# Sixteen-head attentions: scores in row groups, reads in column groups, the mask moved to VectorE

## The edit

In the function for the 16-head attentions:

- The spread tile is 128 x 4 x 128 instead of 128 x 16 x 128: quarter c uses the 32 rows 32c to 32c+31 alone. The four score matmuls of a block take 32 rows each, write four banks, and are issued in two pairs.
- The mask matmul is gone. Queries are scaled by -1/sqrt(8), the mask is +1e30 in place of -1e30, and VectorE runs one tensor_tensor_reduce for each head (128 x 128): it adds the mask, writes the sum to the tile of weights and takes the row minimum. The separate maximum and subtraction are gone. ScalarE takes the exponential for each head (128 x 128) with scale -1 and the minimum as its bias.
- In the read the values (128 x 32, zero-padded from 9 columns) are stationary and the weights (128 x 128) moving; head h of a quarter writes the rows 32h to 32h+31 of one bank. ScalarE copies this bank (128 x 512), TensorE turns it back with four transposes, and VectorE normalises from there.
- The copy of the turned weights moves from ScalarE to VectorE; they have one bank instead of two, four buffers instead of three. The weights have eight buffers instead of four.
- The order of the programs changes: VectorE works one block ahead on the scores, and the read runs two quarters behind the turning.

```diff
@@ -1150,30 +1150,31 @@
         rows = {n: v for n, v in (("v", bv), ("o", bo)) if v is not None}
         bcol = {n: st.sb(f"b{n}", [128, 1]) for n in columns}
         brow = {n: st.sb(f"b{n}", [128, D]) for n in rows}
-        hmask = st.sb("hmask", [128, H])
+        hmask = st.sb("hmask", [128, Q])
         qt, kt = ([st.sb(f"{n}{i}", [128, GT]) for i in range(2)] for n in ("qt", "kt"))
         low = None if softmax else st.sb("low", [128, 2, GT])
-        spread = [st.sb(f"spread{i}", [128, H, T]) for i in range(2)]
-        v1 = [st.sb(f"v1{i}", [128, GB, H, HD + 1]) for i in range(2)]
-        prob = [st.sb(f"prob{i}", [128, Q, T]) for i in range(4)]
-        turned = [st.sb(f"turned{i}", [128, Q, T]) for i in range(3)] if softmax else prob
-        top = st.sb("top", [128, 2, Q])
-        rec, o, ot = st.sb("rec", [128, 2, H]), st.sb("o", [128, 2, D]), [st.sb(f"ot{i}", [128, GT]) for i in range(2)]
+        spread = [st.sb(f"spread{i}", [128, Q, T]) for i in range(2)]
+        v1 = [st.sb(f"v1{i}", [128, GB, H, 32]) for i in range(2)]
+        prob = [st.sb(f"prob{i}", [128, Q, T]) for i in range(2 * Q)]
+        turned = [st.sb(f"turned{i}", [128, Q, T]) for i in range(4)] if softmax else prob
+        top = st.sb("top", [128, 2 * Q, Q])
+        rec, o, low_o, ot = st.sb("rec", [128, 2, H]), st.sb("o", [128, 2, D]), st.sb("read_t", [128, GT]), [st.sb(f"ot{i}", [128, GT]) for i in range(2)]
         neg = st.sb("neg", [128, NB if mode == "masked" else 1, T])
         mask_in = st.sb("mask_in", [128, NB, T], I32) if mode == "masked" else None
         S = {n: st.sem(n) for n in (
             "loaded", "cleared", "row_loaded", "mask_loaded", "masked", "bias_scaled", "ones_set", "q_made", "k_made", "v_made",
             "q_low", "k_low", "q_exp", "k_exp", "q_kept", "k_kept", "v_kept", "spread", "scores", "max_taken", "shifted",
-            "weights", "turned", "turned_kept", "read", "normed", "o_turned", "o_kept", "out_made", "added")}
+            "weights", "turned", "turned_kept", "read", "read_kept", "read_turned", "normed", "o_turned", "o_kept", "out_made", "added")}
         dchain = Chain(st.sem("dve_order"))
         V, A_, P_, E_ = nc.vector, nc.scalar, nc.gpsimd, nc.tensor
         ps = m.ps
         n_load = 16 * (4 + len(columns) + 1)
         n_rows = 16 * len(rows)
-        score = lambda k: ps[:, k % 3, :].rearrange("p (h t) -> p h t", t=T)
-        tp = lambda k: ps[:, 3 + k % 2, :].rearrange("p (h t) -> p h t", t=T)
-        read = lambda n: ps[:, 5 + n % 2, 0:H * (HD + 1)].rearrange("p (h d) -> p h d", d=HD + 1)
-        otp = lambda n: ps[:, 5 + n % 2, 256:256 + T]
+        score = lambda k: ps[:, k % Q, :].rearrange("p (h t) -> p h t", t=T)
+        tp = ps[:, 4, :].rearrange("p (h t) -> p h t", t=T)
+        read_t = ps[:, 5, :]
+        read = ps[:, 6, :].rearrange("p (h d) -> p h d", d=32)
+        otp = ps[:, 6, 0:T]
         big = ps[:, 7, :]
         with nc.Block() as block:
             @block.sync
...
@@ -1199,10 +1200,10 @@
                     g, j = n // GB, n % GB
                     pool.wait_ge(S["k_kept"] if softmax else S["q_kept"], g + 1)
                     if n >= 2:
-                        pool.wait_ge(S["scores"], Q * (n - 1))
+                        pool.wait_ge(S["scores"], 2 * (n - 1))
                     side = kt[g % 2] if softmax else qt[g % 2]
-                    P_.tensor_tensor(spread[n % 2][:], over(side[:, j * T:(j + 1) * T].unsqueeze(1), 128, H, T),
-                                     over(hmask[:].unsqueeze(2), 128, H, T), ALU.mult).then_inc(S["spread"], 1)
+                    P_.tensor_tensor(spread[n % 2][:], over(side[:, j * T:(j + 1) * T].unsqueeze(1), 128, Q, T),
+                                     over(hmask[:].unsqueeze(2), 128, Q, T), ALU.mult).then_inc(S["spread"], 1)
 
             @block.tensor
...
@@ -1236,29 +1237,25 @@
                             ins = E_.matmul(big[:, c], m.ones[:, 0:T], brow["o"][:], start=False, stop=True)
                     ins.then_inc(S["out_made"], 1)
 
-                def scores(k):
-                    n, c = k // Q, k % Q
+                def scores(n, half):
                     g, j = n // GB, n % GB
-                    if c == 0:
-                        pe.wait_ge(S["spread"], n + 1)
-                        pe.wait_ge(S["q_kept"], g + 1)
-                        pe.wait_ge(S["k_kept"], g + 1)
-                    if k >= 3:
-                        pe.wait_ge(S["shifted"], k - 2)
+                    pe.wait_ge(S["spread"], n + 1)
+                    pe.wait_ge(S["q_kept"], g + 1)
+                    pe.wait_ge(S["k_kept"], g + 1)
+                    if n >= 1:
+                        pe.wait_ge(S["max_taken"] if softmax else S["shifted"], Q * (n - 1) + 2 * half + 2)
                     side = qt[g % 2] if softmax else kt[g % 2]
-                    ins = E_.matmul(ps[:, k % 3, :], side[:, j * T:(j + 1) * T], spread[n % 2][:, Q * c:Q * (c + 1), :],
-                                    start=True, stop=not softmax)
-                    if softmax:
-                        mask = neg[:, n:n + 1, :] if mode == "masked" else neg[:]
-                        ins = E_.matmul(ps[:, k % 3, :], m.ident[:], over(mask, 128, Q, T), start=False, stop=True)
+                    for c in (2 * half, 2 * half + 1):
+                        rows_ = slice(32 * c, 32 * (c + 1))
+                        ins = E_.matmul(ps[:, c, :], side[rows_, j * T:(j + 1) * T], spread[n % 2][rows_], start=True, stop=True)
                     ins.then_inc(S["scores"], 1)
 
                 def turn(k):
                     pe.wait_ge(S["weights"], k + 1)
-                    if k >= 2:
-                        pe.wait_ge(S["turned_kept"], k - 1)
+                    if k >= 1:
+                        pe.wait_ge(S["turned_kept"], k)
                     for h in range(Q):
-                        ins = E_.transpose(tp(k)[:, h, :], prob[k % 4][:, h, :], m.ident[:])
+                        ins = E_.transpose(tp[:, h, :], prob[k % (2 * Q)][:, h, :], m.ident[:])
                     ins.then_inc(S["turned"], 1)
 
                 def read_out(k):
@@ -1266,17 +1263,25 @@
                     pe.wait_ge(S["turned_kept"] if softmax else S["shifted"], k + 1)
                     if c == 0:
                         pe.wait_ge(S["v_kept"], n // GB + 1)
-                        if n >= 2:
-                            pe.wait_ge(S["o_kept"], n - 1)
-                    weights = turned[k % 3] if softmax else prob[k % 4]
+                        if n >= 1:
+                            pe.wait_ge(S["read_kept"], n)
+                    weights = turned[k % 4] if softmax else prob[k % (2 * Q)]
                     for h in range(Q):
-                        ins = E_.matmul(read(n)[:, Q * c + h, :], weights[:, h, :], v1[n // GB % 2][:, n % GB, Q * c + h, :],
-                                        start=True, stop=True)
+                        ins = E_.matmul(read_t[32 * h:32 * (h + 1), c * T:(c + 1) * T], v1[n // GB % 2][:, n % GB, Q * c + h, :],
+                                        weights[:, h, :], start=True, stop=True)
                     ins.then_inc(S["read"], 1)
+
+                def read_turn(n):
+                    pe.wait_ge(S["read_kept"], n + 1)
+                    if n >= 1:
+                        pe.wait_ge(S["o_kept"], n)
+                    for c in range(Q):
+                        ins = E_.transpose(ps[:, 6, c * T:(c + 1) * T], low_o[:, c * T:(c + 1) * T], m.ident[:])
+                    ins.then_inc(S["read_turned"], 1)
 
                 def o_turn(n):
                     pe.wait_ge(S["normed"], n + 1)
-                    E_.transpose(otp(n), o[:, n % 2, :], m.ident[:]).then_inc(S["o_turned"], 1)
+                    E_.transpose(otp, o[:, n % 2, :], m.ident[:]).then_inc(S["o_turned"], 1)
 
                 pe.wait_ge(S["loaded"], n_load)
                 q_project(0)
...
-                    if k + 2 < UNITS:
-                        scores(k + 2)
-                    if softmax and k < UNITS:
-                        turn(k)
-                    if 1 <= k <= UNITS:
-                        read_out(k - 1)
-                    if k % 4 == 2 and k >= 6:
-                        o_turn((k - 6) // 4)
-                    g, r = k // 16, k % 16
-                    if r == 3 and g >= 1:
-                        out_project(g - 1)
-                    if r == 5 and g + 1 < NG:
-                        q_project(g + 1)
-                    if r == 7 and g + 1 < NG:
-                        k_project(g + 1)
-                    if r == 9 and g + 1 < NG:
-                        v_project(g + 1)
+                for half in range(4):
+                    scores(half // 2, half % 2)
+                for n in range(NB + 3):
+                    g, j = n // GB, n % GB
+                    for c in range(Q):
+                        k = Q * n + c
+                        if softmax and k < UNITS:
```

(174 more changed lines are left out.)

1 line of the change is left out of this document (removed).

## The computation

```python
# masked (l1x) and causal (l3h) attention, per sequence
q, k, v = x @ Wq + bq, keys @ Wk + bk, keys @ Wv + bv        # split into 16 heads of 8
att = einsum("bhqd,bhkd->bhqk", q, k) / 8 ** 0.5
att = softmax(where(mask, att, -big), axis=-1)
y = einsum("bhqk,bhkd->bhqd", att, v) @ Wo + bo
# linear attention (l3a): q, k = elu(q) + 1, elu(k) + 1
y_t = (sum over s <= t of (q_t . k_s) v_s) / (sum over s <= t of q_t . k_s + 1e-6)
```

## Baseline

| | |
|---|---|
| time, median of 3 runs | 6593.83 us (6585.35 to 6599.23) |
| profiled execution | 6589.43 us, span 6587.6 us |
| mean granted clock of TensorE, whole span | 0.815 |
| TensorE matmuls busy | 4798.3 us (73%) |
| TensorE weight loads busy | 3772.7 us (57%) |
| VectorE busy | 3560.2 us (54%) |
| ScalarE busy | 1976.1 us (30%) |
| GpSimd busy | 880.4 us (13%) |

### Profiler output for the unedited kernel

One profiled execution on the slowest core, in us unless ns is written; L12 is line 12 of the kernel. 1 busy time (PEld: TensorE's weight loads), 2 busy tenths in 40 slices (PEclk: granted clock), 3 DMA queues, 4 the chain that ended last, 5 costly groups with the idle time before them and its releaser, 6 DMA issues. The chain is left out here.

```text
span 6587.6 us, 81755 instructions
## 1 busy us (share of the span) xinstructions
PE 4798.3 (73%) x31688; PEld 3772.7 (57%) x31688; DVE 3560.2 (54%) x5761; ACT 1976.1 (30%) x4088; POOL 880.4 (13%) x493
## 2 busy tenths in 40 slices
PE   5612249999999999969966577774675945399748
PEld 3312137778777788756656355553574734266548
DVE  3386635555655555644433688885413563544544
ACT  1101023333333333323412555641032021234304
POOL 0000010000000000012204111110064410022103
PEclk6556668999999999879978799995588975699869
DMA  1000021111111111110011111110121000000011
GB/s 30 0 4 0 0 88 45 39 36 43 44 44 40 44 36 43 38 44 1 1 30 54 37 46 46 46 39 0 52 34 33 1 1 4 2 3 1 2 45 37
DMA packets 275987, 186.21 MB, mean 28 GB/s; under 512 B 213315, under 2 KB 245839, under 8 KB 266274
## 3 DMA queue, kind: packets, MB, share of 16 engines
q1 hardware_dynamic: 259586, 162.95, 8.6%
q0 software_dynamic: 16032, 18.17, 1.5%
HBM read 144.44 MB, written 36.63 MB: 27 GB/s over the span
## 5 line engine op out<-in xcount | busy, mean ns | idle before, releaser
L765 PE MATMUL banks<-x_norm_t,l1a_taps 128*128 128x128 f32 (+3 forms) x4096 | 546.8, 289 | 50.6 <-POOL l1a_taps L733 50.6
L765 PEld LDWEIGHTS banks<-x_norm_t,l1a_taps 128*128 128x128 f32 x4096 | 499.8, 200 | 105.0 <-POOL l1a_taps L733 51.0
L2318 PEld LDWEIGHTS banks<-l2a_state,ident 128*128 128x128 f32 x2048 | 273.1, 213 | 221.6 <-DVE l2a_state L2481 203.1
L2318 PE MATMUL banks<-l2a_state,ident 128*128 128x128 f32 x2048 | 289.6, 301 | 149.7 <-DVE l2a_state L2481 149.7
L190 PE MATMUL banks<-ident,x_norm 128*128 128x128 f32 x352 | 63.5, 365 | 425.7 <-DVE x_norm L155 249.5
L2472 DVE TENSOR_TENSOR_SCAN l2a_state<-l2a_decay,banks 128x1024 f32<-128x1024 f32 x128 | 292.2, 2283 | 67.8 <-PE banks L2307 65.9
L2402 ACT ACTIVATE l2a_decay<-l2a_dt,l2a_rate 128x127 f32<-128x127 f32 x1024 | 304.9, 388 | 21.5 <-DVE l2a_state L2472 21.3
L190 PEld LDWEIGHTS banks<-ident,x_norm 128*128 128x128 f32 x352 | 60.9, 197 | 428.2 <-DVE x_norm L155 251.4
L743 POOL TENSOR_TENSOR l1a_v<-l1a_v,l1a_k_root 128x1024 f32<-128x1024 f32 x32 | 60.8, 1900 | 1770.3 <-ACT l1a_k_root L978 1770.3
L1080 DVE TENSOR_TENSOR l1a_ctmp<-l1a_cy,l1a_ca 128x126 f32<-128x126 f32 (+22 forms) x992 | 253.3, 255 | 56.4 <-DMA l1a_ca<-l1a_blocks 24.0
L926 ACT ACTIVATE x_norm<-banks 128x512 f32<-128x512 f32 x128 | 76.4, 597 | 680.5 <-PE banks L765 680.5
(11 more groups left out here) (742 smaller groups left out, 11219.1 us busy)
## 6 DMA issues: line engine op xcount, KB each, us to landing
l1a_decay<-l1a_decay_rows SPq DMA_DIRECT2D x32, 1024.0 KB, 4.6
x_norm<-l2a_c_rows SPq DMA_DIRECT2D x32, 1024.0 KB, 4.6
l1a_ca<-l1a_blocks SPq DMA_DIRECT2D x64, 256.0 KB, 3.8
l1a_solved<-l1a_cy SPq DMA_DIRECT2D x64, 128.0 KB, 2.6
l1a_yb<-l1a_solved SPq DMA_DIRECT2D x32, 256.0 KB, 3.3
l1a_taps<-L_attn_conv_rows SPq DMA_DIRECT2D x4, 1536.0 KB
l1a_blocks<-ctx_tok SPq DMA_DIRECT2D x64, 64.0 KB, 1.9
l1a_blocks<-ctx_feat SPq DMA_DIRECT2D x64, 64.0 KB, 1.9
```

What stands on the lines that cost most here:

```text
L765: ins = E_.matmul(out[:, c * T + late:(c + 1) * T], taps[:, 3 - late, w], m.xt[:, b * T:(b + 1) * T - late], start=(late == 0), stop=(late ...
L2318: ins = E_.matmul(ps[:, 4 + c, j * T:(j + 1) * T], m.ident[:], state[h % RING][:, k * T:(k + 1) * T], start=(half == 0 and k == 0), stop=( ...
```

## Expected

TensorE was taken to bound the kernel before, VectorE after. Softmax blocks at 9.9 us save 3.1 x 64 = 200 us and the linear stage 1.8 x 32 = 57, together 257, giving 6335 us, between 6210 and 6450.

## On the chip

Change in run time: -1.5%.

The changed kernel takes 6497.6 us (median of 4 runs, 6486.22 to 6505.43) beside 6595.11 for the kernel before: a ratio of 0.9853, 95% interval 0.9832 to 0.9874, or about 97 us less. That is above the predicted range.

A forecast was written before the change was run, and what follows sets the result against it.

The forecast's parts named there:

- TensorE bounds the stages before, and falls from 13 to some 6 us of work a block with overlap: Softmax blocks: TensorE, the limit before, loses the 3.4 us mask matmul; overlap halves scores and more than halves reads.
- VectorE becomes the limit at 8.4 us: Softmax blocks: sixteen masked reductions, four copies and the rest make 5.1 + 2.8 + 0.5 us of VectorE work a block.
- 0.5 us for VectorE's other work: Softmax blocks: VectorE's work besides the reductions and copies, taken from 188.64 / 32 less eight operations of 0.69.
- TensorE's 9.5 us without overlap: Softmax blocks: TensorE's time a block if row groups and column groups do not overlap, against some 6 us with overlap.
- the sum: Whole kernel: 200 us saved in the softmax stages and 57 in the linear stage, 257 together.
- A stall of 1.5 us for the read bank, 9.9 us a block: Softmax blocks: last turning waits behind the read, whose bank ScalarE copies after four exponentials; 1.5 us added to 8.4.
- Full clock throughout: Softmax blocks: all costed at 9.9 us, with TensorE's lower clock named only in the case for a slower kernel.
- the way to a slower kernel: Reductions twice as long, lower TensorE clock, no overlap: softmax block 14 us, linear 9, about 6690 us; slower given 0.05.
- 57 us in the linear stage: Linear stage: TensorE goes from 8.0 to about 6.2 us a block with part of the overlap, 1.8 x 32 saved.

## Afterwards

### Why the gain was smaller than predicted

The prediction was 6335 us, 257 less than before, within 6210 to 6450; measured were 6497.6, about 97 less. The main cause of the shortfall is the place of two copies in ScalarE's program: in three blocks of four of the softmax stages TensorE stood idle for 1.5 to 3 us until ScalarE had copied the single read bank, or the turned output, because these copies came behind four exponentials, and close to these idle times the clock of TensorE fell to 1.2 GHz. With the two copies put ahead of the exponentials, and nothing else changed, the kernel took 6260.5 us, and the two softmax stages 303.3 and 300.5 us instead of 415.1 and 418.8.

- **TensorE bounds the stages before, and falls from 13 to some 6 us of work a block with overlap: right in kind, somewhat low in size.** Two quarters of scores in different row groups took 1.13 us together where one had taken 1.10, and the read of a quarter 0.43 for 0.96 in column groups. With the copies first, blocks without projections took 7.2 to 7.3 us with TensorE's matmuls busy for 6.7; over a group of four blocks, the projections included as in the 13, they were busy for 8.1 us a block. This, with the mask matmul gone, is why the change is faster at all.
- **VectorE becomes the limit at 8.4 us: wrong.** A masked 128x128 reduction was put at 0.32 us from the duration of a similar operation; in sequence they start 0.21 us apart. VectorE was busy for 6.5 to 6.7 us a block in ordinary blocks. The duration of an operation here is not the spacing of a sequence of them. Two smaller figures do not follow from the rows they are taken from: the 0.5 us for VectorE's other work comes to 0.38 (188.64 / 32 less 8 x 0.69), and TensorE's 9.5 us without overlap, which is no part of the sum, to 10.1 (13.06 less 4 x 0.86, and 0.44 more).
- **A stall of 1.5 us for the read bank, 9.9 us a block: the place was right, the size was not.** The second block of a group took 9.2 us where it ran wholly at full clock, and with VectorE at 6.6 that is 2.6 beyond its work; TensorE itself stood for 1.96. The first block took 10.1 us for another reason: it has projections in it, and TensorE's matmuls were busy for 9.48 us of the one that took 10.20. That the blocks at full clock came out near 9.9 is luck: one term was too large and the other too small.
- **Full clock throughout: the step that failed.** The forecast of 9.9 us a block took every block at full clock; the lower clock was thought of only as the way to a slower kernel, together with no overlap. It came with full overlap: the mean was 0.71 to 0.73 in the softmax stages. A typical group of four blocks took 10.2, 10.0, 13.8 and 17.7 us, 51.7 in place of the predicted 39.6; before it was 14.0, 14.0, 12.3 and 14.0. Adding work of no use to TensorE (each read three times) raised the clock to 0.94 and 0.95 and made the kernel about 42 us faster, though a block at full clock got over a microsecond longer.
- **The end of a group was not in the sum.** The output projection waited behind the same exponentials, and VectorE 5.81 us in turn. Moving the projections later removed that wait in the causal stage (45.4 to 4.5 us on VectorE, 21.2 to 0.4 on TensorE) and gave 39 us of VectorE's back elsewhere; TensorE's wait for the read bank grew from 34.1 to 50.1 us, the clock was no higher and the kernel took 6526.7 us. So this wait is not the cause by itself. With the copies first the block with the output projection took 10.3 us.
- **57 us in the linear stage: 35.3 came.** Groups at full clock took 5.1, 5.1, 5.3 and 10.0 us, 6.4 a block for the predicted 6.2; the start of the stage and part of one group ran at half clock. The same program in another run took 222.7 us, 44.9 less than before.

Of the 24 falls of the clock in the two softmax stages of the changed kernel, 22 come between 0.8 us before and 1.3 us after the end of an idle time, of both matmuls and weight loads, of 1.96 us or more. With the copies first 6 falls are left. The Trainium skill, "TensorE: Matmul & The Clock Gate", section "A second HAM failure mode: psum-queue depth-cycling", describes a kernel in which short idle times between groups of matmuls, while PSUM banks are cycled, make the clock swing between its two levels. The trace agrees, by these falls. The Trainium skill, "TensorEngine Tiling (Array Packing)", section "PSUM Bottleneck", warns that once tiling has made TensorE faster, the copy out of PSUM may bound the work. It does here, not by its own 0.56 us but by its place in ScalarE's order.

How the loss divides between the wait itself and the clock can be read only roughly. One estimate goes by blocks at or near full clock: the first two of a group took 10.1 and 9.2 us, a third at 0.83 of the clock 10.3, and the last, in the kernel with each read three times, 13.8, some 43 in all. Of the 17.3 us between the 51.7 of the typical group and the 34.4 of a group with the copies first, about 9 are then waiting and 8 the clock; the 13.8 holds the added work, so the clock's part may be larger. Another goes by TensorE's waits for the two copies: they were 55.3 us in the causal stage and 7.2 with the copies first, 48 of the 118 us by which this stage got shorter.

What makes the clock fall stays open. The idle time alone does not decide it: with each read three times TensorE still stood 33.9 and 19.7 us at the same two places of the causal stage, and the clock fell there 7 times for 11. Putting the copies first took away the idle time and shortened the blocks at once, so it does not separate the two. And shorter idle times were now and then followed by a fall: with the copies first TensorE still stood for about 0.95 us ahead of each of the 7 output projections inside a softmax stage, and the clock fell behind one of them in each stage.

### What to carry to other kernels

When a change makes the bounding engine faster, the next thing to cost is each place where that engine waits for a copy out of its only buffer, and what stands ahead of that copy in the copying engine's own program; putting two such copies ahead of the exponentials was worth 237 us here, about 10 of them in a stage that the order does not touch. Idle time of TensorE was paid twice in this kernel, as waiting and as a lower clock close behind it, so its blocks had to be costed at both clock levels. If repeating work of no use makes a kernel faster, look for the idle time that it fills or makes up for, and try to remove that instead: here it was worth 237 us against 42.

### What had not been expected of the hardware

Repeating a read sped the kernel up by about 42 us although TensorE's waits stayed; what rose was the clock. In the changed kernel most falls of the clock in the softmax stages came at idle times of about 2 or 3 us, once in a block of about 10 us or more; with the copies first, in blocks of 7.2 to 10.3 us with no idle time of TensorE over 1.2 us behind the start of a stage, it stayed at 1.0 through most groups. And 32-row float32 matmuls issued in sequence overlapped about twofold: four score records in 1.13 us against two of 128 rows in 1.10. With 32 columns eight read records took 0.43 us, where four turning records of the same width over the whole array took 0.66.
